# Contiguous loads, constants inside the first memory load, and the W1 threshold summed in PSUM

### Which function is being tuned?

```python
def _layernorm(x):
    return (x - mean(x)) / sqrt(var(x) + 1e-5)

def _quantize(W):                       # ternary: -1, 0 or 1
    gamma = jnp.mean(jnp.abs(W))
    return jnp.clip(jnp.round(W / (gamma + EPS)), -1.0, 1.0)

# memory = layernorm(x), ctx = 77 context rows
# upper half: memory shifted by 77 rows, raw ctx rows appended
# lower half: memory shifted by 18 rows, 18 rows of a strided convolution
#             (rate 4, weights conv_w, bias conv_b) appended
x = x + memory_update(ctx, layernorm(x))
y = layernorm(x)
h = relu(y @ quantize(W1).T + b1)       # 512 -> 2048
x = x + h @ quantize(W2).T + b2         # 2048 -> 512
```

### Which lines change?

- The host lays out every load so that one transfer reads one contiguous block of DRAM: memory and x by halves, W1 and W2 part by part, the convolution's weights by k. The output rows are stored in contiguous blocks too. The bytes that go to each partition, and the order of the loads, stay.
- The constants (21 numbers per partition, padded to 32) are columns in front of the first memory block, and arrive with it. Their own load is gone.
- The matrix of ones for W1 holds 0.5 / (NF * D), and a first matmul puts half of EPS into PSUM; what stands in PSUM at the end is the threshold, which the quantising instructions read there. The separate scaling on VectorE is gone; the negated threshold is made after the first half-piece is quantised.
- The first five partial sums are added right after the turns, the other five after the second warm-up. The third warm-up (6 matmuls) is gone.
- ScalarE sums two parts of W1 ahead of the square root, where it summed three, and two behind it; the part displaced comes after the turned tiles.

```diff
-WARM_UP = (28, 14, 6)
-W1_SUM_ORDER = (0, 1, 2, 3, 4, 5, 6, 7, 9, 8)
+WARM_UP = (28, 14)
+W1_SUM_EARLY = (0, 1, 2, 3, 4)
+W1_SUM_LATE = (5, 6, 7, 9, 8)
...
-    x = given("x_rows", (2, P, T, D))
-    memory = given("memory_rows", (2, P, T, D))
+    x = given("x_rows", (2, HALVES, P, TH * D))
+    memory_first = given("memory_first_rows", (P, C_ALL + TH * D))
+    memory = given("memory_rows", (2 * HALVES - 1, P, TH * D))
...
-            def load_rows(dst, src, loaded, g):
-                for j in range(HALVES):
-                    sp.dma_start(dst[:, g, j * TH:(j + 1) * TH, :], src[g, :, j * TH:(j + 1) * TH, :]).then_inc(
-                        loaded[g * HALVES + j], DMA)
-
-            load_rows(xs, memory, xs_loaded, 0)
-            sp.dma_start(consts[:, :], consts_in).then_inc(consts_loaded, DMA)
-            load_rows(x1, x, x_loaded, 0)
+            def load_weights(raw, src, first, count, loaded):
+
+                sp.dma_start(raw[:, first:first + count, :].rearrange("p c d -> p (c d)"),
+                             src[first * P * D:(first + count) * P * D].rearrange("(p f) -> p f", p=P)).then_inc(
+                    loaded, DMA)
+
+            sp.dma_start(consts_xs[:, 0:C_ALL + TH * D], memory_first).then_inc(xs_loaded[0], DMA)
+            load_memory(0, 1)
+            for j in range(HALVES):
+                load_x(0, j)
             for j, (f, n) in enumerate(zip(W1_FIRST, W1_PARTS)):
-                sp.dma_start(w1_raw[:, f:f + n, :], w1[:, f:f + n, :, :].rearrange("p c k m -> p c (k m)")).then_inc(
-                    w1_loaded[j], DMA)
+                load_weights(w1_raw, w1, f, n, w1_loaded[j])
...
-                sp.dma_start(out[0, :, t, :], x1[:, 0, t, :]).then_inc(out_stored, DMA)
+                sp.dma_start(out[0, t], x1[:, 0, t, :]).then_inc(out_stored, DMA)
...
+            nc.gpsimd.memset(thr_units[:, :], THR_UNIT).then_inc(ones_made, 1)
+            nc.gpsimd.memset(eps_part[:, :], 0.5 * EPS / (P * THR_UNIT)).then_inc(ones_made, 1)
...
             root(0, 0, T, T)
-            for j in range(3):
+            for j in range(2):
                 abs_sum_w1(j)
             root(1, 0, T, 2 * T)
-            for j in range(3, 5):
+            for j in range(2, 4):
                 abs_sum_w1(j)
             for t in range(T):
                 first_parts(0, t, ph[t])
-            for j in range(5, len(W1_PARTS)):
+            for j in range(4, len(W1_PARTS)):
                 if j not in DVE_PARTS[0]:
                     abs_sum_w1(j)
...
+            def minus_threshold_w1():
+                nc.vector.tensor_scalar(thr[:, 0, 1:2], po[0][:, 0:1], -1.0, None, ALU.mult).then_inc(thr_ready[0], 1)
...
-            dve.wait_ge(consts_loaded, DMA)
             memory_scales(0, 1)
...
-            threshold(0)
+            dve.wait_ge(total_ready, 1)
             quantise_first_half()
+            minus_threshold_w1()
             for c in range(WQ_LEAD):
                 quantise_w1(c)
-                if c == 0:
-                    minus_threshold(0)
...
-            def w1_total():
-
-                for n, j in enumerate(W1_SUM_ORDER):
+            def w1_threshold(j):
...
-                    last = nc.tensor.matmul(po[0][:, 0:1], ones[:, :], wsum[:, 0, j:j + 1], start=(n == 0),
-                                            stop=(n == len(W1_SUM_ORDER) - 1))
-                last.then_inc(total_ready, 1)
+                last = nc.tensor.matmul(po[0][:, 0:1], thr_units[:, :], wsum[:, 0, j:j + 1], start=False,
+                                        stop=(j == W1_SUM_LATE[-1]))
+                if j == W1_SUM_LATE[-1]:
+                    last.then_inc(total_ready, 1)
...
+            nc.tensor.matmul(po[0][:, 0:1], thr_units[:, :], eps_part[:, :], start=True, stop=False)
 
             pe.wait_ge(x1_made, 2)
             warm_up(WARM_UP[0])
             for t in range(T):
                 turn(0, t, ph[t])
+            for j in W1_SUM_EARLY:
+                w1_threshold(j)
             warm_up(WARM_UP[1])
-            w1_total()
-            warm_up(WARM_UP[2])
+            for j in W1_SUM_LATE:
+                w1_threshold(j)
```

More of the change, by code:

```diff
@@ L41 @@
 W1_PARTS = (2, 2, 2, 2, 2, 2, 1, 1, 1, 1)
+THR_UNIT = 0.5 / (NF * D)
 W2_PARTS = (4, 4, 4, 2, 2)
@@ L58 @@
 C_B1 = 5
-C_ALL = C_B1 + CF
+C_ALL = 32
 def firsts(parts):
@@ L76, in given @@
         return nc.dram_tensor(name, shape, F32, kind="ExternalInput").ap()
-    x = given("x_rows", (2, P, T, D))
-    memory = given("memory_rows", (2, P, T, D))
+    x = given("x_rows", (2, HALVES, P, TH * D))
+    memory_first = given("memory_first_rows", (P, C_ALL + TH * D))
+    memory = given("memory_rows", (2 * HALVES - 1, P, TH * D))
     windows = given("window_rows", (P, D))
[L81 to L84, removed]
+    w1 = given("w1", (P * CF * D,))
+    w2 = given("w2", (P * CF * D,))
+    conv_w = given("conv_w", (CD, P, RATE * D))
     conv_b = given("conv_b", (1, D))
     b2 = given("b2", (1, D))
-    out = nc.dram_tensor("out_rows", (2, P, T, D), F32, kind="ExternalOutput").ap()
+    out = nc.dram_tensor("out_rows", (2, T, P, D), F32, kind="ExternalOutput").ap()
     with ExitStack() as stack:
@@ L101, in xattn_ffn_program @@
         x1 = sb("x1", [P, 2, T, D], F32)
-        xs = sb("xs", [P, 2, T, D], F32)
+        consts_xs = sb("consts_xs", [P, C_ALL + 2 * T * D], F32)
+        consts = consts_xs[:, 0:C_ALL]
+        xs = consts_xs[:, C_ALL:].rearrange("p (g t d) -> p g t d", g=2, t=T)
         xt_hi = sb("xt_hi", [P, CD, G], F16)
@@ L118, in xattn_ffn_program @@
         b2_all = sb("b2_all", [P, D], F32)
-        consts = sb("consts_sb", [P, C_ALL], F32)
         b1_s = sb("b1_s", [P, CF], F32)
@@ L123, in xattn_ffn_program @@
         ones = sb("ones", [P, P], F32)
+        thr_units = sb("thr_units", [P, P], F32)
         eps = sb("eps", [P, 1], F32)
         wsum = sb("wsum", [P, 2, len(W1_PARTS)], F32)
+        eps_part = sb("eps_part", [P, 1], F32)
         w2_abs = sb("w2_abs", [P, 1], F32)
@@ L152, in z_bank @@
             return ph[(c + 2 * g) % MM1_BANKS]
-        consts_loaded = sem("consts_loaded")
         xs_loaded = [sem(f"xs_loaded{j}") for j in range(2 * HALVES)]
@@ L220, in _, with load_memory, load_x @@
         def _(sp):
-            def load_rows(dst, src, loaded, g):
-                for j in range(HALVES):
-                    sp.dma_start(dst[:, g, j * TH:(j + 1) * TH, :], src[g, :, j * TH:(j + 1) * TH, :]).then_inc(
-                        loaded[g * HALVES + j], DMA)
-            load_rows(xs, memory, xs_loaded, 0)
-            sp.dma_start(consts[:, :], consts_in).then_inc(consts_loaded, DMA)
-            load_rows(x1, x, x_loaded, 0)
+            def load_memory(g, j):
+                n = g * HALVES + j
+                first = C_ALL + n * TH * D
+                sp.dma_start(consts_xs[:, first:first + TH * D], memory[n - 1]).then_inc(xs_loaded[n], DMA)
+            def load_x(g, j):
+                sp.dma_start(x1[:, g, j * TH:(j + 1) * TH, :].rearrange("p t d -> p (t d)"), x[g, j]).then_inc(
+                    x_loaded[g * HALVES + j], DMA)
+            def load_weights(raw, src, first, count, loaded):
[6 more added lines that the diff above has]
+                load_x(0, j)
             for j, (f, n) in enumerate(zip(W1_FIRST, W1_PARTS)):
-                sp.dma_start(w1_raw[:, f:f + n, :], w1[:, f:f + n, :, :].rearrange("p c k m -> p c (k m)")).then_inc(
-                    w1_loaded[j], DMA)
+                load_weights(w1_raw, w1, f, n, w1_loaded[j])
             sp.dma_start(conv_rows[:, :], windows).then_inc(windows_loaded, DMA)
             for j, (f, n) in enumerate(zip(W2_FIRST, W2_PARTS)):
-                sp.dma_start(w2_raw[:, f:f + n, :], w2[:, f:f + n, :]).then_inc(w2_loaded[j], DMA)
+                load_weights(w2_raw, w2, f, n, w2_loaded[j])
             sp.dma_start(conv_bias[COMP_AT:P, :], conv_b.to_broadcast([STRIP, D])).then_inc(conv_bias_loaded, DMA)
@@ L238, in _ @@
             sp.dma_start(b2_sum[0:1, :], b2).then_inc(b2_loaded, DMA)
-            load_rows(xs, memory, xs_loaded, 1)
-            load_rows(x1, x, x_loaded, 1)
+            for j in range(HALVES):
+                load_memory(1, j)
+            for j in range(HALVES):
+                load_x(1, j)
             for k in range(CD):
                 sp.wait_ge(w1_quant, (k + 1) * RATE)
-                sp.dma_start(conv_wt[:, k * RATE:(k + 1) * RATE, :], conv_w[:, k * RATE:(k + 1) * RATE, :]).then_inc(
+                sp.dma_start(conv_wt[:, k * RATE:(k + 1) * RATE, :].rearrange("p r d -> p (r d)"), conv_w[k]).then_inc(
                     conv_w_loaded[k], DMA)
@@ L248, in _ @@
                 sp.wait_ge(x1_biased, T + t + 1)
-                sp.dma_start(out[0, :, t, :], x1[:, 0, t, :]).then_inc(out_stored, DMA)
+                sp.dma_start(out[0, t], x1[:, 0, t, :]).then_inc(out_stored, DMA)
             for t in range(T - 1):
                 sp.wait_ge(out_ready, T + t + 1)
```

(51 more changed lines are left out.)

### What did one profiled run look like?

How to read it: one execution, slowest core, us unless ns; L and a number is a source line. 1 busy time by engine, 2 the same in 40 slices (tenths; PEclk the granted TensorE clock), 3 DMA queues, 4 the chain that set the end, 5 groups by cost and what they waited for, 6 DMA issues and landing times.

```text
span 156.7 us, 1881 instructions; the slowest of 8 cores (151.7 to 156.7 us)
## 1 busy us (share of the span) xinstructions
PE 133.7 (85%) x690; PEld 67.1 (43%) x690; DVE 110.4 (70%) x208; ACT 65.5 (42%) x110; POOL 69.0 (44%) x49
## 2 busy tenths in 40 slices
PE   0007559999999999799987989999999999999993
PEld 0005358734444442244432345444444444444582
DVE  0379299588889996999899996787788766520110
ACT  3001878139995999300000024777767730000000
POOL 3000980199999619999997000000000000499000
PEclk9999956879999999999999999999999999999999
DMA  5999999999997706000000000000000000003811
GB/s 148 200 295 297 321 290 380 322 297 297 304 405 280 274 15 253 4 0 0 0 0 4 0 0 0 0 2 4 0 0 0 0 0 0 4 0 142 274 52 67
DMA packets 5530, 19.32 MB, mean 123 GB/s; under 512 B 753, under 2 KB 1009, under 8 KB 4626
## 3 DMA queue, kind: packets, MB, share of 16 engines
q1 hardware_dynamic: 5522, 19.22, 38.5%
HBM read 17.12 MB, written 2.10 MB: 123 GB/s over the span
## 4 chain that ended last, share of the span: by engine, by line
PE 49%; DVE 27%; DMA 9%; ACT 8%; SPq 2%; issue 2%; POOL 2%; DVEq 0%
PE ph L721 21%; PE po L747 13%; DMA w_raw<-w 9%; DVE w_q L495 8%; DVE bn L408 4%; DVE h_lo L501 4%; PE po L815 3%; DVE w_q L488 3%; ACT w_q L323 2%; PE ph L697 2%; PE ps L692 2%; ACT h_hi L350 2%; ACT h L354 2%; PE ph L734 2%; PE ps L815 2%
## 5 line engine op out<-in xcount | busy, mean ns | idle before, releaser
L275 POOL TENSOR_SCALAR neg<-w_raw,thr 128x512 f16<-128x512 f32 x28 | 50.1, 1807 | 12.1 <-DVE thr L464 12.1
L721 PE MATMUL ph<-xt_hi,w_q 128*128 128x512 f16 x128 | 49.4, 386 | 0.1
L721 PE MATMUL ph<-xt_lo,w_q 128*128 128x512 f16 x128 | 49.3, 385 | 0.0
L294 POOL TENSOR_TENSOR x<-x,b_all 128x512 f32<-128x512 f32 x8 | 9.8, 1266 | 50.2 <-DVE b_all L657 50.2
L501 DVE TENSOR_TENSOR h_lo<-h,h_hi 128x512 f16<-128x512 f32 x32 | 22.8, 715 | 9.0 <-ACT h L354 9.0
L350 ACT ACTIVATE h_hi<-ph,b_s 128x512 f16<-128x512 f32 x32 | 22.4, 701 | 13.9 <-PE ph L721 13.9
L354 ACT ACTIVATE h<-ph,b_s 128x512 f32<-128x512 f32 x32 | 22.4, 700 | 0.0
L721 PEld LDWEIGHTS ph<-xt_hi,w_q 128*128 128x128 f16 x128 | 12.7, 99 | 16.2 <-issue 1.4
L692 PE MATMUL ps<-ident 128*128 128x256 f16 x48 | 8.3, 348 | 12.7 <-DVE x L442 12.7
L721 PEld LDWEIGHTS ph<-xt_lo,w_q 128*128 128x128 f16 x128 | 12.6, 99 | 15.1 <-issue 0.8
L747 PE MATMUL po<-w_q,h_hi 128*128 128x512 f16 x48 | 18.2, 379 | 0.0
(11 more groups left out here) (82 smaller groups left out, 158.6 us busy)
## 6 DMA issues: line engine op xcount, KB each, us to landing
w_raw<-w SPq DMA_DIRECT2D x8, 512.0 KB, 14.8
w_raw<-conv_w SPq DMA_DIRECT2D x4, 1024.0 KB, 8.2
w_raw<-w SPq DMA_DIRECT2D x3, 1024.0 KB, 19.6
xs<-memory_rows SPq DMA_DIRECT2D x4, 512.0 KB, 14.3
x<-x_rows SPq DMA_DIRECT2D x4, 512.0 KB, 16.3
out_rows<-x SPq DMA_DIRECT2D x7, 256.0 KB, 2.7
w_raw<-w SPq DMA_DIRECT2D x4, 256.0 KB, 16.7
conv_rows<-window_rows SPq DMA_DIRECT2D x1, 256.0 KB, 15.9
```

The source lines that it names most:

```text
L275: nc.gpsimd.tensor_scalar(neg[:, n % NEG_RING, :], raw[:, c, :], thr[:, w, 1:2], None, ALU.is_lt).then_inc(ready, 1)
L294: nc.gpsimd.tensor_tensor(x1[:, g, t, :], x1[:, g, t, :], b2_all[:, :], ALU.add).then_inc(x1_biased, 1)
L721: last = nc.tensor.matmul(z_bank(g, c)[:, :], w1_q[:, c, k * P:(k + 1) * P], part[:, k, :], start=(k == 0 and part is xt_hi), stop=(k == C ...
```

### How fast was the old version?

| | |
|---|---|
| time, median of 3 runs | 158.83 us (158.38 to 159.0) |
| span of the profiled execution, slowest core (core 5) | 156.7 us |
| spans of the 8 cores | 151.7 to 156.7 us |
| TensorE busy (matmul) | 133.7 us, 85% |
| VectorE busy | 110.4 us, 70% |
| ScalarE busy | 65.5 us, 42% |
| GpSimd busy | 69.0 us, 44% |
| read from HBM per core | 17.12 MB |

### What did the forecast say?

The prediction took the moment layer 1 starts on the slowest core to set the end. Threshold 1.6 us, clock 0.5 and loads 0.3 summed to 2.4 us saved, giving 156.4 us, range 153.2 to 159.0 us.

### What happened to the run time?

Change in run time: -0.9%.

The changed kernel takes 157.95 us (median of 20 runs, 156.39 to 160.4), the kernel before 158.82 us (20 runs); the medians differ by 0.5%. Every ratio with an interval in this document leaves out the runs in which one die was over 1% longer than the other at a lower clock, or which took over 1.5% more than the fastest run of the same kernel (8 of the 20 here). So taken, the ratio is 0.991, with a 95% interval of 0.988 to 0.994: faster by 0.9%, where 1.5% was forecast (156.4 us).

What follows compares the result with a forecast made beforehand.

Steps and rivals of the forecast that it cites:

- the start of layer 1 sets the end: Core 5, slowest: 4.0 of its 5.0 us longer span than core 0 exist before its first layer 1 matmul.
- the root no longer waits for the third sum of W1: ScalarE on core 5: with two sums ahead, the normalisation's square root starts at 17.65 instead of 19.27, 1.6 us earlier.
- the term of 1.6 us for the threshold: Before layer 1 on core 5: partial sums done early make the threshold whole 1.4 us earlier; dropping VectorE's scaling gives 0.2 us.
- the clock was to give 0.5 us: TensorE, core 5's first 16 layer 1 matmuls: a third of the loss from 3.5 to 5.1 us won back, 0.5 us.
- The way to the other side: Later sums on quick cores, layer 1 at half clock everywhere (1.6 us lost), loads no faster: 160.0 us; chance of slower 0.18.
- 0.3 us for the loads: DMA, full to 37 us: dropping the constants' own issue of 0.42 us and contiguous rows landing earlier give 0.3 us together.

### Why the prediction came out as it did

**The main cause.** The whole measured gain comes from how the data are laid out, not from the threshold. With contiguous blocks and the constants in the first memory load alone the kernel took 156.39 against 158.37 us, a ratio of 0.990 (0.986 to 0.994); with all of the change it was 0.991 (0.988 to 0.994). The loads land earlier: ScalarE's first sum of W1 starts at 12.62 us in the mean of the cores instead of 14.16, layer 1 at 26.56 instead of 28.35. Over all runs the mean span of the cores fell from 154.39 to 152.65 us. Taken apart, the constants alone gave 0.992 (0.988 to 0.995) and the blocks alone 0.994 (0.989 to 0.998); the mean span fell by 0.86 us with the first and by 0.15 us with the second, so the blocks' own part is weakly shown, and why both together bring more than the two parts is open.

**Right in part: the start of layer 1 sets the end.** From the mean start of layer 1 to the mean end, the eight kernels profiled took 125.6 to 126.5 us, while the start itself moved from 28.35 to 26.56. But that rest is not the same on every core. With the change it was 125.2 to 125.3 us on the three cores whose clock stayed full (first 16 matmuls of layer 1 in 3.63 us) and 126.8 to 128.0 us on the five that had half clock in these matmuls (5.31 to 6.46 us). So the end is set by the start and by the clock found there.

**Right in direction: the root no longer waits for the third sum of W1.** It was to start 1.6 us earlier. It starts at 16.14 us in the mean instead of 18.29, but 1.4 us of this come with the layout alone (16.85); ScalarE's order adds 0.7. With the old order put back into the changed kernel the root was 1.0 us later and the ratio still 0.989: this part brought no gain that was measured.

**Wrong: the term of 1.6 us for the threshold.** With five partial sums added early and no scaling on VectorE, the threshold was to be ready that much sooner. It held that "three of the rest finished as ScalarE comes by, only two follow the last sum". TensorE's queue was not read to its end. The fifth sum is ahead of the second warm-up, and ScalarE now makes it after the turned tiles; so the warm-up waits 0.93 to 0.96 us on every core. Where the clock stayed full, that cost nothing: the first quantising instruction came 0.77 us after ScalarE's last sum on core 0. On the slowest core the clock fell to half during the warm-up (2.54 us instead of 1.69), and all five late sums followed it (2.13 us instead of 1.18), so 2.5 us passed. Four of the eight cores took 2.0 to 2.8 us for this step; with the layout alone it was 0.9 to 1.1 us on every core. The new threshold alone, with the old loads, showed no gain: mean span 154.35 against 154.39 us over all runs.

**Wrong in sign: the clock was to give 0.5 us.** With the turns earlier, TensorE was to win back a third of what half clock had cost layer 1 on the slowest core. On the slowest core of the changed kernel layer 1 starts 1.56 us earlier than on that of the kernel before, and its first 16 matmuls take 6.46 us instead of 5.09, at a granted clock of 0.50. Taking the wait ahead of the warm-up away brought the latest start of layer 1 from 28.75 to 27.26 us and the ratio stayed at 0.991: the clock then fell in layer 1's first microseconds on six of eight cores. The first 16 matmuls took over 4 us on four cores of the kernel before, on five with the change, on six in this kernel and on three with the layout alone. What makes the clock fall is open. The absence of the third warm-up was not tried alone. With the wait gone one core instead of four had half clock already in the second warm-up or the late sums; but with the wait, four cores kept full clock through them.

**The way to the other side came in part.** It had half clock at layer 1 on every core, later sums on the quick cores and no faster loads, 160.0 us. Half clock came on five of eight cores; the quick core 0 started layer 1 earlier (25.35 instead of 26.32 us), and the loads did land earlier.

**Far too small: 0.3 us for the loads.** The layout alone brought 1.05%, which is 1.7 us of 158.4. From 8 to 21 us the mean rate of the cores was 317 GB/s before and 328 with the layout alone, but 325 in a kernel with the old loads and the new threshold, so that stretch does not tell them apart. From 2 to 8 us the three kernels whose loads were strided (in one of them all but the first) had 212 to 234 GB/s, and the five with every load a contiguous block 248 to 264. Between the kernel before and the layout alone, both stretches together are 0.28 MB more by 21 us, by an estimate about 0.9 us of loading at 317 GB/s. On blocks, the Trainium skill ("DMA: Bandwidth & Descriptors", the table of latency and other measured facts) has copies that lose rate where rows in DRAM lie a large power of two apart, 512 KiB and more, and advises padding or contiguous tiles. W1's rows here were 32 KiB apart, far closer, and the gain of the blocks alone was 0.6%: the same direction, much smaller. On the constants, the same page (Specifications) puts the least transfer for full rate at 512 bytes. The constants' rows had 84 bytes; without their load the kernel was 0.8% faster, which agrees in direction. Whether it was the 128 small packets, the issue of 0.42 us or the first block's own layout that counted isn't told apart by these runs.

So the time fell inside the range by luck, through two errors of opposite sign: 2.1 us counted for threshold and clock that didn't come, and 1.4 us too little for the loads. The range, 153.2 to 159.0 us, was also wide enough to hold the unchanged kernel's 158.82.

### What carries over to other kernels?

Where loads keep the DMA engines full up to the stage that sets the end, lay out every transfer as one block and let small tables ride in a large one before anything is reordered on the engines. When a reduction is to be done part by part, follow the consumer's queue instruction by instruction: one early part that its producer makes late holds back all that stands behind it, warm-ups included, and whether that costs anything depends on the clock (0.77 us to the next step at full clock, 2.5 us at half). An earlier start of a matmul stage has to be priced with the clock that it will find there.

### What did the hardware show that was not expected?

The clock fell to its lower level with no wait of TensorE over 1 us in the microseconds before: on the slowest core of the changed kernel the longest from 18 to 28 us were 0.69 us ahead of the turns and 0.94 us ahead of the second warm-up, and the clock was at 0.50 from 25 to 34 us. Nor do these pauses tell the cores apart: core 0 of the same execution waited 1.44 us ahead of the turns and 0.94 us ahead of the warm-up, and its clock stayed at 1.00 until 39 us.

In the changed kernel's profiled execution all four cores of die 0 had a granted clock of 0.81 from 40 to 46 us, while the four of the other die had 1.00. Windows of core 0 and of core 4:

```profile
42.00:46.00 4.00, 4.00 (x17) 1.63 (x15) 3.96 (x7) 1.89 (x5) 4.00 (x4) 0.81 1.05 354
```

```profile
42.00:46.00 4.00, 4.00 (x20) 1.84 (x19) 3.96 (x7) 1.89 (x5) 4.00 (x3) 1.00 1.03 346
```

Core 0 nevertheless has the shortest span of all, 150.6 us. VectorE was busy 3.96 of these 4 us on both, with seven instructions each, and from the start of layer 1 to the end core 0 took 125.2 us and core 4 125.3: no loss shows. The Trainium skill ("TensorE: Matmul & The Clock Gate", section "Seeing it yourself") tells of a limit at 13/16 of full speed for a whole die once three of its cores run dense matmuls. 13/16 is 0.8125, so the level and its reach over one die agree with this trace. That three busy cores are enough to bring it is not borne out on the other die, whose cores do the same work and kept 1.00.
